# Mamba scan with a mixture of experts on one core: expert units start at other steps, the null matmuls go, rows and weights of a tile are loaded apart

## The chip, the cores and the metric

The kernel runs on one core of a Trainium2 chip. The metric is the device time in microseconds (us), lower is better. The engines are TensorE (PE, with its weight loads as PEld), VectorE (DVE), ScalarE (ACT), GpSimd (POOL) and SyncE (SP), which issues nearly all DMAs.

## The reference

Eight sequences of 1024 rows by 128 go through a bidirectional Mamba block, a layer norm, a mixture of experts (each row picks two of eight experts) and a second layer norm. All is float32.

```
xn = layernorm(x) * gamma + beta
for each direction:                       # forward, and on the reversed rows
    u, z = split(xn @ in_w.T); u = silu(causal_conv(u))          # 256 channels, 4 taps
    dt, B, C from u                                              # 16 states
    h[t] = exp(dt[t] * A) * h[t-1] + dt[t] * B[t] * u[t]         # the scan over 1024 steps
    y = (h . C + u * D) * silu(z);  out += y @ out_w.T
x = layernorm(x + (x + out_fwd + out_bwd))
top 2 of 8 experts by x @ Wg + bg, softmax of the two
per expert e: y_e = (silu(x @ W1[e] + b1) * (x @ W0[e] + b0)) @ W2[e] + b2
x = layernorm(x + sum of the two weighted y_e)
```

## The kernel before, in words

One list of events, ITERATION, is written for one sequence ("batch" here) and gone through for b = -2 to 11; an event with offset -1 belongs to the batch before, and so on, so that the work of several batches is mixed. Every engine takes its own events of this list in order, and semaphores hold it where data are missing. Each engine's program is therefore fixed.

A batch has 64 steps: 4 segments (2 directions by 2 chunks of 512 time steps) of 16 states. "Local step" is the place in the 16. In each step DVE makes one drive, `drive0` (L1142), and runs two scans (L1165), one for each half of the channels; ACT makes the decays (L766, L778, L784); the other half's drive comes from POOL (L995) on nine of 16 states, and on seven from ACT and four PE transposes (L797, L681: the "turned" states). POOL multiplies the states by C (L1006) and PE adds them up with eight transposes into `y_acc` (L600). A state ring of four and a ring of five row buffers (`rows_bc`, loaded by SP at L558) couple the engines: none can run more than a few steps ahead.

The null passes are in `sum_states` (L594): before PE waits for POOL's product of a step, it issues two bf16 matmuls of 512 columns with zero operands into `y_acc`. They add zero. They stand in 15 of the 16 steps of a segment.

FINISH and PREPARE place the tiles of the segment before and after on local steps: `u` (four taps, L630) on 0 and 1, `z` (L636) on 4 and 5, `xdbl`, `dt` and so on later; `turn` and `out` of the segment before on 2, 3 and 5. All PE tiles share three PSUM banks in turn, and a tile waits until the bank of the third tile before it has been emptied by ACT or DVE.

The experts: 23 tiles of 128 sorted rows make 12 units of two tiles (the last has one). UNIT_STARTS says at which step a unit begins: `g` tiles on its first two steps (bias L726, four matmuls L729), `fold` on the third (the down product of the unit before, L711 and L714, and the transposes of the next unit's rows, L720), the unit's `silu` on ACT (L836), `h` tiles on the next two, `hg` on DVE (L1187). Steps 64 and up lie in the next iteration. `tile_load` (L515) is SP's: rows, W1, bias, W0 and W2 of a tile, five DMAs on one semaphore, weights in a ring of four, W2, bias and rows in a ring of six. Units of the last batch, and the second half of the one before, run after the last scan. This stretch is called the tail here, and the steps before the first expert unit the head.

Two of ACT's function tables are in use: one holds Silu, the other Exp and Ln. After a silu of a unit ACT loads the Exp table again (L758), except where z's silu (`zsilu`, local step 7) follows at once.

The rows go back by 16 gathers on POOL (L1037), one per step from step 41, and `combine` (L1210) adds all 16 weighted blocks on DVE at step 58.

Of the kernel before, what the change touches and what calls it, by code (L numbers as in the profile page):

```python
# [14 lines left out]
P = 128  # L15
# [18 lines left out]
TILE_DMAS = 5  # L34
# [10 lines left out]
NULL_PASSES = 2  # L45
# [5 lines left out]
PREPARE = {0: ("u", 0), 1: ("u", 1), 4: ("z", 0), 5: ("z", 1), 8: ("xdbl", 0), 10: ("dt", 0), 11: ("dt", 1)}  # L51
# [5 lines left out]
OUT_COMBINE = 58  # L57
# [74 lines left out]
def slot_events(k):  # L132
# [50 lines left out]
    if k == OUT_COMBINE:  # L183
        events.append(("combine", -2))
# [5 lines left out]
    return events + ffn_slot(k, "tile_load") + ffn_slot(k, "y_store")  # L190
# [80 lines left out]

def tiles_in(u):
# [4 lines left out]
def build(nc, a, out):  # L277
# [4 lines left out]
    with ExitStack() as ctx:  # L282
# [6 lines left out]
        def sem(name):  # L289
# [30 lines left out]
        nulls = sb("nulls", [P, CH], BF16)  # L320
# [97 lines left out]
        chosen_ready, slots_ready, scattered, gathered, combined = (  # L418
            sem(n) for n in ("chosen_ready", "slots_ready", "scattered", "gathered", "combined"))
        tile_loaded = [sem(f"tile_loaded_{i}") for i in range(RING)]  # L420
# [4 lines left out]
        consts_ready, nulls_ready = sem("consts_ready"), sem("nulls_ready")  # L425
# [64 lines left out]

        def row(q, k):
            return (q * STEPS + k) % ROWS
# [8 lines left out]
        def _(sp):  # L501
# [13 lines left out]
            def tile_load(q, i):  # L515
# [3 lines left out]
                if i == 0:  # L519
                    sp.wait_ge(scattered, 16 * 2 * BLK * (q + 1))  # L520
                    sp.wait_ge(slots_ready, q + 1)
# [7 lines left out]
                sp.dma_start(xs[:, slot, :], x_sorted[q % 2][i * P:(i + 1) * P, :]).then_inc(tile_loaded[slot], 16)  # L529
                sp.dma_start(w1[:, at % W_RING, :], a["W1"][bass.ds(e, 1), :, :].rearrange("o d h -> d (o h)")).then_inc(tile_loaded[slot], 16)  # L530
                sp.dma_start(bias[:, slot, :], bias_rows[bass.ds(e, 1), :, :].rearrange("o r c -> r (o c)")).then_inc(tile_loaded[slot], 16)  # L531
# [833 lines left out]
```

## Time and profile before

| | us |
|---|---|
| median of 3 runs (lowest, highest) | 2746.88 (2745.79, 2747.82) |
| the profiled execution | 2745.54 |
| its span, first to last instruction | 2743.8 |
| the time around the span | 1.7 |
| mean granted TensorE clock, as a share of 2.4 GHz | 0.909 |

The page gives busy times of each engine and, in 40 slices of the span, the granted clock of TensorE (PEclk). The windows view gives the same for stretches that one chooses, the waits view says who waited for whom, and the timeline lists instructions by start time. In a timeline the duration of a matmul includes its way through the array, so what a matmul costs where PE is never idle is read from the start of one row to the start of the next.

### The profile page before, as it was taken

The page shows a single profiled execution, that of the slowest core. Times are in us where ns is not written, and L with a number is a line of the kernel's source. Part 1 is how long each engine was busy: PE and PEld are TensorE (multiplying, and loading weights), DVE is VectorE, ACT ScalarE, POOL GpSimd, SP SyncE. Part 2 cuts the span into 40 slices and gives each one's busy share as a digit, 9 for nine tenths or more (in the row PEclk, how much of TensorE's full clock was granted, in tenths as well). Part 3 has the DMA queues.
Part 4 walks back from the last instruction along what each step waited for, and adds up shares of the span by engine and source line. Part 5 has one row for each costly group of instructions (what it writes and reads, how often), then busy time and mean ns, then how long its engine had stood idle before and what let it go on. Part 6 is the DMA issues. An engine that isn't in the chain of part 4 may idle for free. (4 is left out here: it accounts for less than half of the span.)

```text
span 2743.8 us, 43340 instructions
## 1 busy us (share of the span) xinstructions
PE 2314.7 (84%) x13802; PEld 1684.4 (61%) x13802; DVE 2023.9 (74%) x2869; ACT 1958.7 (71%) x3540; POOL 1931.5 (70%) x1135
## 2 busy tenths in 40 slices
PE   4878677998989899888999899889989889878773
PEld 2555445766666666656666666666667666666563
DVE  3899986788778887688777887788877897783121
ACT  4878666787777777778777777778777777764442
POOL 2999688766877687865978678876879669782202
PEclk8999888999999999989999899999999999998986
DMA  4444335655565555655566555565556555655552
GB/s 137 159 149 164 111 126 180 204 187 172 187 200 188 171 194 194 191 181 172 185 200 196 180 175 185 188 207 175 173 185 209 170 179 180 208 182 154 163 148 68
DMA packets 325651, 478.54 MB, mean 174 GB/s; under 512 B 32024, under 2 KB 207408, under 8 KB 325424
## 3 DMA queue, kind: packets, MB, share of 16 engines
q1 hardware_dynamic: 317232, 458.97, 52.0%
q0 software_dynamic: 8192, 16.79, 1.9%
q8 instruction: 111, 1.82, 0.3%
q14 instruction: 116, 0.95, 0.1%
HBM read 445.82 MB, written 29.83 MB: 173 GB/s over the span
## 5 line engine op out<-in xcount | busy, mean ns | idle before, releaser
L1006 POOL TENSOR_TENSOR state<-state,rows_bc 128x1024 f32<-128x1024 f32 x512 | 1207.7, 2360 | 359.4 <-DVE last L1173 231.1
L600 PE MATMUL y_acc<-ident,state 128*128 128x128 f32 x4096 | 568.5, 285 | 79.4 <-POOL state L1006 79.3
L600 PEld LDWEIGHTS y_acc<-ident,state 128*128 128x128 f32 x4096 | 505.6, 148 | 205.1 <-POOL state L1006 115.2
L1165 DVE TENSOR_TENSOR_SCAN state<-decay,last,drive 128x512 f32<-128x512 f32 x400 | 497.7, 1272 | 71.5 <-DVE drive L1142 32.4
L1165 DVE TENSOR_TENSOR_SCAN state<-decay,drive 128x512 f32<-128x512 f32 x400 | 475.0, 1213 | 37.9 <-ACT decay L778 26.3
L729 PE MATMUL scratch<-xsT,w 128*128 128x128 f32 x2944 | 474.4, 310 | 0.0
L729 PEld LDWEIGHTS scratch<-xsT,w 128*128 128x128 f32 x2944 | 399.0, 210 | 102.1 <-issue 102.1
L995 POOL TENSOR_TENSOR drive<-dtu,rows_bc 128x512 f32<-128x512 f32 x288 | 367.6, 1276 | 94.3 <-DMA rows_bc<-bc_rows 72.7
L766 ACT ACTIVATE decay<-dt,a_neg 128x512 f32<-128x512 f32 x512 | 364.6, 713 | 5.5 <-POOL dt L1013 4.2
L1142 DVE TENSOR_TENSOR drive<-dtu,rows_bc 128x512 f32<-128x512 f32 x512 | 348.8, 681 | 16.2 <-DMA rows_bc<-bc_rows 13.2
L595 PE MATMUL y_acc<-nulls 128*128 128x512 bf16 x960 | 308.0, 405 | 0.0
L911 ACT ACTIVATE g_act<-scratch 128x512 f32<-128x512 f32 x184 | 109.6, 596 | 247.2 <-PE scratch L729 243.5
L797 ACT ACTIVATE drive_turned<-dtu_turned,b_turned 128x128 f32<-128x128 f32 x896 | 283.7, 390 | 0.0
L1187 DVE TENSOR_TENSOR hg<-scratch,g_act 128x512 f32<-128x512 f32 x184 | 125.1, 680 | 209.3 <-PE scratch L729 207.1
L1037 POOL DMA_INDIRECT y_back<-y_sorted,slots x128 | 125.1, 977 | 186.0 <-DMA y_sorted<-ys 155.7
L630 PE MATMUL scratch<-xnT,in_u 128*128 128x512 f32 x512 | 241.5, 616 | 0.5 <-ACT raw L927 0.5
L778 ACT ACTIVATE decay<-dt,a_neg 128x512 f32<-128x512 f32 x288 | 197.3, 685 | 48.7 <-DVE state L1165 48.7
L726 PE MATMUL scratch<-which,bias 12*128 12x512 bf16 x368 | 151.2, 411 | 83.9 <-DVE state L1165 53.7
L714 PE MATMUL scratch<-w,hg 128*128 128x128 f32 x1472 | 216.4, 291 | 0.0
L1165 DVE TENSOR_TENSOR_SCAN state<-turned_decay,last,scratch 128x512 f32<-128x512 f32 x112 | 141.4, 1262 | 96.1 <-PE scratch L681 96.1
L1165 DVE TENSOR_TENSOR_SCAN state<-turned_decay,scratch 128x512 f32<-128x512 f32 x112 | 134.7, 1203 | 92.6 <-PE scratch L681 92.6
L714 PEld LDWEIGHTS scratch<-w,hg 128*128 128x128 f32 x1472 | 181.1, 194 | 12.5
(148 smaller groups left out, 3168.7 us busy)
## 6 DMA issues: line engine op xcount, KB each, us to landing
rows_bc<-bc_rows SPq DMA_DIRECT2D x512, 512.0 KB, 4.4
w<-in_W SPq DMA_DIRECT2D x552, 256.0 KB
xs<-x_sorted SPq DMA_DIRECT2D x184, 64.0 KB
y_sorted<-ys SPq DMA_DIRECT2D x88, 128.0 KB, 3.7
xn<-in_x SPq DMA_DIRECT2D x8, 512.0 KB, 6.1
res<-in_x SPq DMA_DIRECT2D x8, 512.0 KB, 8.4
out<-x SPq DMA_DIRECT2D x8, 512.0 KB, 5.3
x_sorted<-y_back SPq DMA_DIRECT2D x2, 1472.0 KB, 9.1
```

What stands on the lines that cost most here:

```text
L595: pe.matmul(y_acc[:, 0:2, :].rearrange("p i e -> p (i e)"), nulls[:, 0:P], nulls[:], start=False, stop=False, skip_group_check=True)
L600: mm = pe.matmul(y_acc[:, i, h * P:(h + 1) * P], state[:, k % 4, h, i * P:(i + 1) * P], ident[:], start=False, stop=(n == N - 1), is_trans ...
L630: mm = pe.matmul(bank, in_u[:, d, t, i * P:(i + 1) * P], xnT[:, d, c * CH + t:c * CH + t + CH], start=(t == 0), stop=(t == TAPS - 1))
L714: mm = pe.matmul(rows, hg[:, t % 2, j * P:(j + 1) * P], w2[:, slot, j, :], start=False, stop=(j == HB - 1), skip_group_check=True)
L729: mm = pe.matmul(bank[:, j * P:(j + 1) * P], w[:, tile_index(q, s) % W_RING, j * P:(j + 1) * P], xsT[:, s // 2 % 2, s % 2, :], start=False ...
L766: act.activation(decay0[:, k % 4, :], dt[:, s % 2, 0, :], ACT.Exp, scale=a_neg[:, s // NC, 0, n:n + 1]).then_inc(decay0_ready, 1)
L778: act.activation(decay1[:], dt[:, s % 2, 1, :], ACT.Exp, scale=a_neg[:, s // NC, 1, n:n + 1]).then_inc(decay1_ready, 1)
L797: ins = act.activation(drive_turned[:, nth % 2, j, :], dtu_turned[:, s % 2, j, :], ACT.Copy, scale=b_turned[:, s % 2, j, n:n + 1])
L995: pool.tensor_tensor(drive1[:, nth % 2, :], dtu1[:, s % 2, :], rows_bc[:, row(q, k), 0, :], ALU.mult).then_inc(drive1_ready, 1)
L1006: pool.tensor_tensor(state[:, k % 4], state[:, k % 4], rows_bc[:, row(q, k), 1:2, :].to_broadcast([P, NH, CH]), ALU.mult).then_inc(product ...
L1142: dve.tensor_tensor(drive0[:], dtu0[:], rows_bc[:, row(q, k), 0, :], ALU.mult).then_inc(drive0_ready, 1)
L1165: dve.tensor_tensor_scan(state[:, k % 4, h, :], decay, drive, last[:, n, h:h + 1] if s % NC else 0.0, ALU.mult, ALU.add).then_inc(scan_rea ...
```

## The change

- UNIT_STARTS: units begin on local steps 7, 11 and 2 instead of 5, 10 and 15, so that no expert tile stands on local steps 0 and 1. The `z` tiles stand on 3 and 6 instead of 4 and 5.
- The null passes and their operand are gone.
- The rows of a tile (`xs_load`) are loaded apart from its weights, on the fourth and fifth step of the unit two before, with semaphores of their own; `fold` waits for rows only, and `g` for the weights.
- In the last batch the row buffers of the scan, free by then, serve as five more places for W1 and W0: nine instead of four.
- `combine` is cut in eight, one block of rows on every second step from 45, each waiting for its own two gathers, which now come in pairs from step 43.
- From b = 8 on (the tail) the Exp table is loaded before `root` and `ratio` instead of after each unit's silu.

```diff
-TILE_DMAS = 5
+W_DMAS = 4
...
-NULL_PASSES = 2
...
-PREPARE = {0: ("u", 0), 1: ("u", 1), 4: ("z", 0), 5: ("z", 1), 8: ("xdbl", 0), 10: ("dt", 0), 11: ("dt", 1)}
+PREPARE = {0: ("u", 0), 1: ("u", 1), 3: ("z", 0), 6: ("z", 1), 8: ("xdbl", 0), 10: ("dt", 0), 11: ("dt", 1)}
...
-OUT_COMBINE = 58
+COMBINE = {45 + 2 * i: i for i in range(BLK)}
...
-GATHER = {41 + i: i for i in range(2 * BLK)}
+GATHER = {43 + i: i for i in range(2 * BLK)}
...
-UNIT_STARTS = (37, 42, 47, 53, 58, 63, 69, 74, 79, 85, 90, 95)
-AROUND = (32,) + UNIT_STARTS + (100,)
+UNIT_STARTS = (39, 43, 50, 55, 59, 66, 71, 75, 82, 87, 91, 98)
+AROUND = (34,) + UNIT_STARTS + (101,)
...
+            ffn_at(start_of(u - 2) + 3 + j if u > 1 else start_of(-1) - 1 + 2 * u + j, "xs_load", 2 * u + j)
             ffn_at(start_of(u - 1) - 1 + j, "tile_load", 2 * u + j)
...
+def tile_weights():
+
+    used, places = {}, []
+    for q in range(B):
+        for i in range(TILES):
+            at = len(places)
+            nth = i % (ROWS + W_RING)
+            if q < B - 1:
+                place = at % W_RING
+            elif nth < ROWS:
+                place = W_RING + nth
+            else:
+                place = nth - ROWS
+            uses = used.setdefault(place, [])
+            places.append((place, len(uses), uses[-1] if uses else None))
+            uses.append(at)
+    return places
...
+            def xs_load(q, i):
...
+                if at >= RING:
+                    q0, i0 = divmod(at - RING, TILES)
+                    sp.wait_ge(scratch_ready, TILE_AT["fold", q0, i0 // 2 - 1] + 1)
+                sp.dma_start(xs[:, slot, :], x_sorted[q % 2][i * P:(i + 1) * P, :]).then_inc(xs_loaded[slot], 16)
...
-                if at >= W_RING:
-                    sp.wait_ge(scratch_ready, TILE_AT["h", *divmod(at - W_RING, TILES)] + 1)
+                if prior is not None:
+                    sp.wait_ge(scratch_ready, TILE_AT["h", *divmod(prior, TILES)] + 1)
+                elif place >= W_RING:
+                    sp.wait_ge(product_ready, B * STEPS)
...
-                else:
-                    for _ in range(NULL_PASSES):
-                        pe.matmul(y_acc[:, 0:2, :].rearrange("p i e -> p (i e)"), nulls[:, 0:P], nulls[:],
-                                  start=False, stop=False, skip_group_check=True)
...
-                            pe.wait_ge(tile_loaded[at % RING], 16 * TILE_DMAS * (at // RING + 1))
+                            pe.wait_ge(xs_loaded[at % RING], 16 * (at // RING + 1))
...
+                    if name == "g":
+                        place, nth_use, _ = W_PLACES[at]
+                        pe.wait_ge(w_loaded[place], 16 * W_DMAS * (nth_use + 1))
...
                     elif name == "silu":
                         silu(b + off, *arg)
-                        if follower[0] != "zsilu":
+                        if follower[0] != "zsilu" and b < B:
                             exp_ln_tables()
...
+            def combine(q, i):
+
+                dve.wait_ge(gathered[i], 16 * 2 * (q + 1))
+                link(dve.scalar_tensor_tensor(x1[:, q % 2, i, :], y_back[:, i, :], weight1[:, q % 2, i:i + 1],
+                                              x1[:, q % 2, i, :], ALU.mult, ALU.add))
+                ins = dve.scalar_tensor_tensor(x1[:, q % 2, i, :], y_back[:, BLK + i, :], weight2[:, q % 2, i:i + 1],
+                                               x1[:, q % 2, i, :], ALU.mult, ALU.add)
```

PE at the start of a segment, before: local steps 0 and 1, from the first `u` tile to the sum that opens step 2.

```order
L630 MATMUL scratch<-xnT,in_u 128x512 x4
L726 MATMUL scratch<-which,bias 128x512
L729 MATMUL scratch<-xsT,w 128x128 x4
L595 MATMUL y_acc<-nulls 128x512 x2
L600 MATMUL y_acc<-ident,state 128x128 x8
L630 MATMUL scratch<-xnT,in_u 128x512 x4
L711 MATMUL scratch<-bias,wide 128x128
L714 MATMUL scratch<-w,hg 128x128 x4
L711 MATMUL scratch<-bias,wide 128x128
L714 MATMUL scratch<-w,hg 128x128 x4
L720 MATMUL scratch<-ident,xs 128x128 x2
L590 MATMUL y_acc<-ident,du 128x128 x8
```

The same place after: the expert tile and the fold are gone from between the `u` tiles, and there is no null pass.

```order
L641 MATMUL y_acc<-ident,state 128x128 x8
L671 MATMUL scratch<-xnT,in_u 128x512 x4
L641 MATMUL y_acc<-ident,state 128x128 x8
L671 MATMUL scratch<-xnT,in_u 128x512 x4
L635 MATMUL y_acc<-ident,du 128x128 x8
```

ACT at local step 7, before: the unit's silu, z's silu and u's silu stand in one session between two table loads.

```order
L836 ACT_TABLE_LOAD
L836 ACTIVATE g_act<-g_act 128x1024
L842 ACTIVATE gate<-gate 128x1024
L845 ACTIVATE uc<-uc 128x1024
L758 ACT_TABLE_LOAD
L766 ACTIVATE decay0<-dt,a_neg 128x512
```

After: z's and u's silu have a session of their own at step 7, and the unit's silu one at step 9.

```order
L886 ACT_TABLE_LOAD
L886 ACTIVATE gate<-gate 128x1024
L889 ACTIVATE uc<-uc 128x1024
L802 ACT_TABLE_LOAD
...
L880 ACT_TABLE_LOAD
L880 ACTIVATE g_act<-g_act 128x1024
L802 ACT_TABLE_LOAD
```

SP for one tile of the last batch, before: the rows lead the tile's five DMAs.

```order
L528 TENSOR_LOAD expert
L529 DMA xs<-x_sorted_1 128x128
L530 DMA w1<-in_W1 128x512
L531 DMA bias<-bias_rows 12x384
L532 DMA w0<-in_W0 128x512
L533 DMA w2<-in_W2 128x4x128
```

After: the rows of two tiles come ahead, and W1 and W0 go to the row buffers.

```order
L554 DMA xs<-x_sorted_1 128x128 x2
L572 TENSOR_LOAD expert
L573 DMA rows_bc<-in_W1 128x512
L574 DMA bias<-bias_rows 12x384
L575 DMA rows_bc<-in_W0 128x512
L576 DMA w2<-in_W2 128x4x128
```

## Rows read from the trace of the kernel before

**Rows 1.** Page, parts 1 and 5: busy times, and the costliest group.

```profile
PE 2314.7 (84%) x13802; PEld 1684.4 (61%) x13802; DVE 2023.9 (74%) x2869; ACT 1958.7 (71%) x3540; POOL 1931.5 (70%) x1135
...
L1006 POOL TENSOR_TENSOR state<-state,rows_bc 128x1024 f32<-128x1024 f32 x512 | 1207.7, 2360 | 359.4 <-DVE last L1173 231.1 <-DVE state L1165 124.2
```

**Rows 2.** Windows: head (two), one full batch, tail; first line: columns.

```profile
core 0: us, PE busy (x) PEld busy (x) DVE busy (x) ACT busy (x) POOL busy (x), PEclk, DMA share, GB/s
62.00:297.00 235.00, 189.34 (x1034) 125.71 (x1035) 214.52 (x258) 181.82 (x345) 208.97 (x109) 0.91 0.41 143
297.00:434.00 137.00, 99.78 (x517) 69.56 (x516) 121.54 (x169) 95.92 (x188) 111.67 (x65) 0.84 0.39 132
...
1454.00:1772.00 318.00, 284.75 (x1727) 207.64 (x1726) 251.58 (x353) 242.01 (x440) 240.48 (x141) 0.92 0.58 186
...
2514.00:2706.00 192.00, 154.14 (x863) 117.35 (x861) 30.63 (x74) 88.73 (x120) 30.55 (x32) 0.87 0.52 151
```

**Rows 3.** Waits of one full batch, 1454 to 1772 us: total, times, longest.

```profile
PE scratch L642 <- ACT uc L845: 10.6, 4, 4.5
...
POOL state L1006 <- DVE last L1173: 33.7, 11, 5.0
...
DVE state L1165 <- PE scratch L681: 29.0, 8, 7.1
...
ACT g_act L911 <- PE scratch L729: 23.9, 21, 3.7
```

**Rows 4.** Timeline of PE, 1400 to 1500 us: start, duration, instruction.

```profile
1406.08 0.59 PE L595 MATMUL y_acc<-nulls 128*128 128x512 bf16 x2
1406.51 1.04 PE L600 MATMUL y_acc<-ident,state 128*128 128x128 f32 x8
...
1451.47 1.06 PE L595 MATMUL y_acc<-nulls 128*128 128x512 bf16 x2
1452.33 1.26 PE L600 MATMUL y_acc<-ident,state 128*128 128x128 f32 x8
...
1462.71 3.60 PE L630 MATMUL scratch<-xnT,in_u 128*128 128x512 f32 x8
1466.25 0.22 PE L711 MATMUL scratch<-bias,wide 12*128 12x128 bf16 x1
```

**Rows 5.** Timeline of ACT, 1410 to 1420 us.

```profile
1413.68 1.28 ACT L836 ACT_TABLE_LOAD   x1
```

**Rows 6.** Timeline of DVE, 1500 to 1512 us, and at the end of the span.

```profile
1503.87 5.55 DVE L1215 SCALAR_TENSOR_TENSOR x<-y_back,weight,x 128x128 f32<-128x128 f32 x16
...
2728.70 4.42 DVE L1215 SCALAR_TENSOR_TENSOR x<-y_back,weight,x 128x128 f32<-128x128 f32 x16 [25.35 <-DMA y_back<-y_sorted,slots]
```

**Rows 7.** Timeline of PE, 346.5 to 353.7 us.

```profile
347.40 1.91 PE L600 MATMUL y_acc<-ident,state 128*128 128x128 f32 x8
349.11 1.06 PE L681 MATMUL scratch<-ident,drive_turned 128*128 128x128 f32 x4
```

**Rows 8.** Windows there, columns as in the first windows group.

```profile
346.90:350.20 3.30, 3.30 (x15) 2.88 (x14) 2.96 (x4) 2.83 (x4) 3.30 (x3) 0.50 0.96 314
350.30:353.60 3.30, 1.28 (x10) 0.94 (x8) 3.09 (x7) 0.00 (x0) 1.76 (x1) 1.00 0.41 166
```

**Rows 9.** Timeline of DVE in the tail: first `hg` of two units, five units apart.

```profile
2637.39 0.69 DVE L1187 TENSOR_TENSOR hg<-scratch,g_act 128x512 f32<-128x512 f32 x1 [13.28 <-PE scratch L729]
...
2695.95 0.69 DVE L1187 TENSOR_TENSOR hg<-scratch,g_act 128x512 f32<-128x512 f32 x1 [7.24 <-PE scratch L729]
```

**Rows 10.** Timeline of PE in the tail: one unit, from its first `h` to the next.

```profile
2648.15 0.39 PE L726 MATMUL scratch<-which,bias 12*128 12x512 bf16 x1
...
2656.54 0.33 PE L720 MATMUL scratch<-ident,xs 128*128 128x128 f32 x1 [0.21 <-DMA w<-in_W]
2660.23 0.33 PE L720 MATMUL scratch<-ident,xs 128*128 128x128 f32 x1 [3.36 <-DMA w<-in_W]
2660.49 0.39 PE L726 MATMUL scratch<-which,bias 12*128 12x512 bf16 x1
```

More of the change, by code:

```diff
@@ L182, in slot_events @@
         events.append((ROUTE[k][0], -1, ROUTE[k][1]))
-    if k == OUT_COMBINE:
-        events.append(("combine", -2))
+    if k in COMBINE:
+        events.append(("combine", -2, COMBINE[k]))
     events += [e for e in NORMS.get(k, []) if e[0] != "root"]
@@ L189, in slot_events @@
         events.append(("scatter", -1, SCATTER[k]))
-    return events + ffn_slot(k, "tile_load") + ffn_slot(k, "y_store")
+    return events + ffn_slot(k, "xs_load") + ffn_slot(k, "tile_load") + ffn_slot(k, "y_store")
 ITERATION = [e for k in range(STEPS) for e in slot_events(k)]
@@ L417, in build @@
             sem(n) for n in ("x1_ready", "gap_ready", "ratio_ready", "comb_ready"))
-        chosen_ready, slots_ready, scattered, gathered, combined = (
-            sem(n) for n in ("chosen_ready", "slots_ready", "scattered", "gathered", "combined"))
-        tile_loaded = [sem(f"tile_loaded_{i}") for i in range(RING)]
+        chosen_ready, slots_ready, scattered, combined = (
+            sem(n) for n in ("chosen_ready", "slots_ready", "scattered", "combined"))
+        gathered = [sem(f"gathered_{i}") for i in range(BLK)]
+        xs_loaded = [sem(f"xs_loaded_{i}") for i in range(RING)]
+        w_loaded = [sem(f"w_loaded_{i}") for i in range(W_RING + ROWS)]
         y_stored = [sem(f"y_stored_{i}") for i in range(2)]
@@ L489, in tile_index, with w_of @@
             return q * TILES + i
+        def w_of(at, name):
+            place = W_PLACES[at][0]
+            if place < W_RING:
+                return (w1 if name == "g" else w0)[:, place, :]
+            return rows_bc[:, place - W_RING, 0 if name == "g" else 1, :]
         def row(q, k):
@@ L568, in _ @@
                         sp.dma_start(out_rows[q], x1[:, q % 2]).then_inc(stored, 16)
+                    elif name == "xs_load":
+                        xs_load(q, *arg)
                     elif name == "tile_load":
@@ L1053, in iteration @@
                         gather(b + off, *arg)
-            pool.memset(nulls[:], 0.0).then_inc(nulls_ready, 1)
             pool.memset(raw[:], 0.0).then_inc(consts_ready, 1)
@@ L1208, in take @@
                     slots_of(nth, q)
-            def combine(q):
-                dve.wait_ge(gathered, 16 * 2 * BLK * (q + 1))
-                for c, w in enumerate((weight1[:, q % 2], weight2[:, q % 2])):
-                    for i in range(BLK):
-                        ins = dve.scalar_tensor_tensor(x1[:, q % 2, i, :], y_back[:, c * BLK + i, :], w[:, i:i + 1],
-                                                       x1[:, q % 2, i, :], ALU.mult, ALU.add)
-                    if c == 0:
-                        link(ins)
-                ins.then_inc(combined, 1)
+            def combine(q, i):
[4 more added lines that the diff above has]
+                                               x1[:, q % 2, i, :], ALU.mult, ALU.add)
+                if i == BLK - 1:
+                    ins.then_inc(combined, 1)
+                else:
+                    link(ins)
             def slots_of(nth, q):
@@ L1312, in iteration @@
                     elif name == "combine":
-                        combine(q)
+                        combine(q, *arg)
                 if b == 0:
```

39 lines of the change are left out of this document (24 added, 15 removed).

## The prediction

> **What bounds the kernel now.** The page's busy times come first [rows 1]: PE is busy for 84% of the span, DVE, ACT and POOL for 70 to 74%. That is a mean over unlike stretches, so the windows are next [rows 2]. The head, where no expert runs beside the scan, has DVE busy for 214.5 of 235 us and PE for 189.3: DVE and POOL set the pace there. In a full batch (318 us, five such in a row) the order turns: PE is busy for 284.8 us, DVE for 251.6, ACT for 242.0, POOL for 240.5. PE is the fullest engine by 33 us, and the other three have some 70 us of air each. The waits of that batch say the same from the other side [rows 3]: DVE waits 29.0 us for the PE transposes of turned drives, ACT 23.9 us for expert tiles, while PE's own longest wait is 10.6 us for u's silu. POOL's 33.7 us behind DVE is the same delay handed on. So beside the experts the scan is bound by PE's queue, with little buffer between the engines. The tail is a third regime: 192 us in which DVE and POOL are nearly idle and PE, busy for 154 by its modelled ends, waits for weights.
>
> The sum below is made against the profiled execution, 2745.5 us, which lies 1.3 us below the median of the runs, 2746.9; nothing hangs on that difference. A measurement of this kernel can tell about 0.2%, 5.5 us, from no change.
>
> **The null passes go.** Where PE is never idle a pair costs the time from its start to the next row's: 0.43 us at the full clock, 0.86 us at the half [rows 4]. Expert units stand beside the scan from step 39 of the second batch to the last scan: 512 - 64 - 39 = 409 steps, and 15 of 16 have a pair, 383. The granted clock of 0.92 in a full batch [rows 2] means a sixth of the time at 1.2 GHz; I take 0.47 us as the mean pair, 180 us in all. Not each is on the path: PE is busy in 285 of 318 us, so I count nine tenths, **-165 us**. In the head PE waits for POOL and the pairs fill that wait: 0. The bounds: -190 if all counts; -60 if DVE, ACT and POOL take the bound after a third of it, since their air, 66 to 78 us a batch, is spread thinly over 64 steps.
>
> **Units move off the `u` tiles.** A `u` tile takes 3.54 us of PE (1462.71 to 1466.25) [rows 4]; before, local steps 0 and 1 held one each with an expert tile or a fold besides, now the `u` tile and the sum alone. DVE's wait of 29.0 us a batch for turned drives [rows 3] is the price of such crowded steps and of the null passes together. I take a quarter of it as this part's own, 7 us in each of 6.4 batches: **-45 us**. Bounds: 0, and -29 x 6.4 = -185, less what the first term has already taken. Moving `z` from 4 and 5 to 3 and 6 changes no count; it goes with this.
>
> **Two more table loads a segment.** Before, the unit's silu shared the session of `zsilu` at local step 7. Now it stands apart at step 9, so each of some 25.6 segments has two loads more, each 1.28 us [rows 5]: 66 us of ACT. What hides them is ACT's air of 76 us a batch [rows 2], most of it spent waiting for PE; if PE gets faster that cover shrinks, and then the decays behind the load are late for DVE. Half: **+33 us**, bounds 0 and +66.
>
> **`combine` in eight pieces.** In a full batch the 16 operations take 5.55 us in a row, and 4.42 us at the end of the span, where POOL is idle [rows 6]: 1.13 us per session, paid by its first operation. Eight sessions instead of one cost seven times that, 8 us of DVE in six batches, 47 us. DVE has 66 us of air a batch and each piece is short, so I count a third: **+15 us**, bounds -10 (one stop of 5.5 us is spread over 15 steps) and +47. The Trainium skill, "SBUF — State Buffer", section "SBUF: two separate sides", says that VectorE and GpSimd take a shared pair of ports as an exclusive lock for a whole instruction. By that rule each of a piece's two operations can be caught by a multiply of POOL (2.36 us each [rows 1]), so 16 stops, twice my 47 us; the row shows only the first caught, and I stay with it. The gathers start two steps later and come in the order of their use; their cost on POOL is the same 16.
>
> **SP.** The DMAs of a tile stay five. `xs_load` comes earlier in SP's queue and waits for a fold that lies a unit back, so `row_load` behind it is not held. `tile_load` now waits for an `h` tile of the same step where units are four steps apart (before: one step back); a `row_load` behind it could be late by an `h` tile and four issues. I cost it at nothing: SP is elsewhere held by POOL's products in the same steps.
>
> **The tail.** From 2637.39 to 2695.95 five units pass [rows 9]: 11.7 us each. PE's own work for one is 8.4 us, from 2648.15 to 2656.54 at the full clock, and then it waits 3.36 us for a tile's last weights before it may transpose that tile's rows [rows 10]. After, `fold` waits for rows only, and in the last batch the weights are asked for after the fold of two units back rather than after its `h`. I take 9.3 us, PE's work and some of the half clock: 16 units x 2.4 = -38 us. The table loads gone there are beside PE's work. The last `combine` overlaps the gathers save for its last block: 4.42 - 0.55 = -4. The unit that began on the scan's last step begins after it now: +4. Together **-38 us**; bounds -10 (11.1 us a unit, if the loads bind) and -55 (8.4 and no wait).
>
> **Sum:** -165 - 45 + 33 + 15 - 38 = -200, so 2745.5 - 200 = **2546 us**.
>
> **The rivals.** (A) *Others take the bound at once.* ACT with its added loads and DVE with the pieces are at once as full as PE: nulls -60, units 0, loads +33, pieces +15, tail -38, in all -50: **2695**. For it: busy times of 240 to 252 us in every other engine; against it: in the head the same engines reach 0.9 of the time with the same rings. (B) *PE was all of it.* Nulls -190, units -100, loads +10, pieces +5, tail -50, in all -325: **2420**. For it: the waits on PE are the longest of DVE and ACT; against it: in a third of the steps PE itself waits for u's silu or a bank.
>
> (C) *Slower: the clock falls.* Without the pairs PE idles more, and half-rate work makes everything behind it late. PE's work in a batch without nulls is about 230 us at the full clock (285 less 60 pairs and the half-rate excess), its waits 33 us. If a share h of the work runs at half rate, the batch takes 230(1+h)+33. The change loses once that passes 318 by the tail's gain spread over the batches, 38/6.4 = 6 us: at h = 0.27, which is 460h = 122 of 324 us at half rate, a granted clock of 0.81. At 0.80 (0.4 of the time, 460h = 0.4T) T is 329: +11 x 6.4 = +70 for the scan, +15 for the head, -38 for the tail, near **2790** before loads and pieces. The head already falls to 0.84 in its second half [rows 2]. Against it: pairs never stood in PE's long gaps, so the falls at those gaps are there today, and the experts fill the rest. And within 346.9 to 350.2 PE did nearly only transposes, at the half clock, and the granted clock was full right after [rows 7, 8]: steps that hold little else are not at half rate for that alone. The Trainium skill, "TensorE: Matmul & The Clock Gate", section "Part 4: PE-mode transpose", says that transposes do not bring TensorE to its higher level. By that rule PE would be at half rate wherever only state sums stand, and the time C's or above; the rows speak against it, and C keeps a small chance. (D) *The change undoes itself:* SP is held by the tighter `tile_load` and rows come late, and with A's losses the time stays within 0.2%.
>
> **How the numbers follow.** Forecast (2470 to 2625): 0.62. A: 0.2. B: 0.1. C: 0.05. D: 0.03. The range of 8 in 10 takes the forecast with its bounds and the nearer half of A and of B: 2450 to 2660. Faster by over 0.2%: 0.92; within 0.2%: 0.03; slower: 0.05.
>
> **What would show it.** Right: a full batch of 288 to 298 us, PE's busy time there down by 30 or more and no longer far above DVE's, DVE's wait for turned drives under 15 us, the granted clock at 0.9 or more, a tail unit of 9 to 10 us with `g`, not `fold`, waiting for weights. Wrong by A: DVE waiting for ACT's decays where today it waits for PE. Wrong by C: a clock of 0.8 in full batches. The first `combine` of each piece over 1 us would show the port's price; `hg` pairs still 11 us apart would show that loads bind the tail.

## The result, and the profile after

The changed kernel takes 2706.1 us (median of 4 runs, 2699.9 to 2720.1), the kernel before in the same comparison 2747.4: the ratio is 0.986, with a 95% interval of 0.982 to 0.990. It is faster by 39 us, where 200 were forecast, and lies above the range. The profiled execution is the longest of the four, 2720.1 us (span 2718.4); the profiles are read for where the time lies, the ratios for how much it is.

The page after, parts 1, 2 and 5, answers to [rows 1]:

```profile
PE 2187.4 (80%) x12842; PEld 1663.7 (61%) x12842; DVE 2134.3 (79%) x2869; ACT 1979.4 (73%) x3560; POOL 1930.9 (71%) x1134
...
PEclk8888777998899889888999889998888888888897
...
L1054 POOL TENSOR_TENSOR state<-state,rows_bc 128x1024 f32<-128x1024 f32 x512 | 1207.2, 2359 | 369.5 <-DVE last L1221 265.7
```

PE's share of the span fell from 84 to 80%, DVE's rose from 74 to 79%, POOL's multiplies are what they were. The granted clock has its lowest slices in the head; its mean over the span is 0.873, 0.909 before.

The windows after (head, its second half, one full batch, a piece of the tail) answer to [rows 2], with the same columns:

```profile
61.00:297.00 236.00, 176.49 (x899) 124.59 (x898) 209.96 (x253) 181.15 (x342) 207.10 (x109) 0.82 0.41 142
302.00:438.00 136.00, 95.46 (x465) 69.15 (x463) 119.72 (x169) 95.64 (x188) 110.83 (x64) 0.74 0.39 133
1542.00:1860.00 318.00, 263.53 (x1606) 200.97 (x1605) 270.07 (x353) 250.84 (x447) 241.12 (x141) 0.91 0.57 186
2530.00:2680.00 150.00, 143.45 (x901) 112.30 (x901) 34.78 (x91) 55.41 (x97) 30.64 (x32) 0.92 0.69 201
```

A full batch still takes 318 us. PE lost 21 us of work in it, and they became idle time. DVE gained 18.5 us of busy time without one instruction more (353 in both). The last scan ends at 2475.6 us before and at 2492.0 after, and what follows it takes 268 us before and 226 after. So the whole gain is the tail's, and the scan lost some 16 us in the profiled executions. The one after is 14 us above its median; as an estimate, with the same tail, the scan at the median is about as long as before.

The waits of that full batch after, answering to [rows 3]:

```profile
POOL state L1054 <- DVE last L1221: 37.6, 16, 5.2
POOL drive L1043 <- DMA rows_bc<-bc_rows: 20.1, 5, 5.8
...
DVE state L1213 <- PE scratch L722: 18.1, 8, 4.4
ACT decay L822 <- DVE state L1213: 17.9, 8, 4.9
...
DVE hg L1235 <- PE scratch L774: 13.4, 6, 5.4
...
PE scratch L752 <- DVE state L1213: 9.3, 3, 4.3
```

DVE waits 11 us less for turned drives than before, but longer for expert tiles (13.4 us, 7.2 before), and PE, ACT and POOL each have waits on DVE's scan. Nobody has taken PE's place: each engine is held by another for short stretches.

DVE's timeline after, 1490 to 1515 us, shows three pieces of `combine`; the row by itself is POOL's multiply beside the first piece:

```profile
1492.31 0.34 DVE L1261 SCALAR_TENSOR_TENSOR x<-y_back,weight,x 128x128 f32<-128x128 f32 x1
1492.68 3.02 DVE L1263 SCALAR_TENSOR_TENSOR x<-y_back,weight,x 128x128 f32<-128x128 f32 x1
...
1501.94 3.59 DVE L1261 SCALAR_TENSOR_TENSOR x<-y_back,weight,x 128x128 f32<-128x128 f32 x1
1505.57 0.35 DVE L1263 SCALAR_TENSOR_TENSOR x<-y_back,weight,x 128x128 f32<-128x128 f32 x1
...
1512.75 1.49 DVE L1261 SCALAR_TENSOR_TENSOR x<-y_back,weight,x 128x128 f32<-128x128 f32 x1
1514.28 0.35 DVE L1263 SCALAR_TENSOR_TENSOR x<-y_back,weight,x 128x128 f32<-128x128 f32 x1
```

```profile
1493.19 2.36 POOL L1054 TENSOR_TENSOR state<-state,rows_bc 128x1024 f32<-128x1024 f32 x1
```

An operation takes 0.35 us alone, 3.0 or 3.6 when it is stopped, and the second of a piece can be stopped too. What stops it shows in the ends: 54 of the 128 take over 0.6 us, 13 of them the second of a piece, and each ends 0.15 to 0.16 us after the end of an instruction of POOL (here at 1495.70 and 1495.55). The groups of DVE give the sum, after and then before:

```profile
L1261 DVE SCALAR_TENSOR_TENSOR x<-y_back,weight,x 128x128 f32<-128x128 f32 x64 | 84.1, 1315 | 21.1 <-DMA y_back<-y_sorted,slots 21.0
...
L1263 DVE SCALAR_TENSOR_TENSOR x<-y_back,weight,x 128x128 f32<-128x128 f32 x64 | 50.8, 794 | 2.3
```

```profile
L1215 DVE SCALAR_TENSOR_TENSOR x<-y_back,weight,x 128x128 f32<-128x128 f32 x128 | 45.4, 425 | 25.6 <-DMA y_back<-y_sorted,slots 25.3
```

134.9 us for 128 operations, where the kernel before has 45.4 us for the same 128.

In the tail DVE's first `hg` of units that follow one another answers to [rows 9]:

```profile
2546.64 0.69 DVE L1235 TENSOR_TENSOR hg<-scratch,g_act 128x512 f32<-128x512 f32 x1 [6.23 <-PE scratch L774]
...
2554.98 0.69 DVE L1235 TENSOR_TENSOR hg<-scratch,g_act 128x512 f32<-128x512 f32 x1 [6.23 <-PE scratch L774]
```

A unit takes 8.3 us, PE's own work, where it took 11.7. PE's waits in the tail before (2480 to 2743 us) and after (2492 to 2718):

```profile
PE scratch L720 <- DMA w<-in_W: 36.5, 20, 4.6
```

```profile
PE scratch L728 <- ACT x L870: 3.7, 1, 3.7
PE scratch L761 <- DMA xs<-x_sorted: 3.7, 1, 3.7
...
PE scratch L771 <- DMA w<-in_W: 1.9, 1, 1.9
```

### The profile page after: what moved, and what is told of

It reads as the page before. It is cut to its first block and busy times, and to the rows that moved or that the text cites. A ratio compares the mean times of both kernels' runs of the same rounds, so it can differ in the third digit from the quotient of the medians.

```text
span 2718.4 us, 41459 instructions
## 1 busy us (share of the span) xinstructions
PE 2187.4 (80%) x12842; PEld 1663.7 (61%) x12842; DVE 2134.3 (79%) x2869; ACT 1979.4 (73%) x3560; POOL 1930.9 (71%) x1134
## 5 line engine op out<-in xcount | busy, mean ns | idle before, releaser
L641 PE MATMUL y_acc<-ident,state 128*128 128x128 f32 x4096 | 606.4, 297 | 124.4 <-POOL state L1054 123.8
L641 PEld LDWEIGHTS y_acc<-ident,state 128*128 128x128 f32 x4096 | 527.1, 156 | 169.2 <-POOL state L1054 150.7
L774 PE MATMUL scratch<-xsT,w 128*128 128x128 f32 x2704 | 451.3, 317 | 0.0
L774 PEld LDWEIGHTS scratch<-xsT,w 128*128 128x128 f32 x2704 | 379.8, 217 | 99.3 <-issue 99.3
L1190 DVE TENSOR_TENSOR drive<-dtu,rows_bc 128x512 f32<-128x512 f32 x512 | 348.5, 681 | 11.7 <-DMA rows_bc<-bc_rows 8.8
L755 PE MATMUL scratch<-w,hg 128*128 128x128 f32 x1472 | 246.7, 318 | 0.0
L755 PEld LDWEIGHTS scratch<-w,hg 128*128 128x128 f32 x1472 | 208.4, 219 | 14.3
L722 PE MATMUL scratch<-ident,drive_turned 128*128 128x128 f32 x896 | 153.8, 299 | 68.2 <-ACT b_turned L941 43.6
L722 PEld LDWEIGHTS scratch<-ident,drive_turned 128*128 128x128 f32 x896 | 112.9, 153 | 133.3 <-issue 115.6
```

The source lines that it names most:

```text
L641: mm = pe.matmul(y_acc[:, i, h * P:(h + 1) * P], state[:, k % 4, h, i * P:(i + 1) * P], ident[:], start=False, stop=(n == N - 1), is_trans ...
L722: mm = pe.transpose(bank[:, j * P:(j + 1) * P], drive_turned[:, nth_turned % 2, j, :], ident[:])
L755: mm = pe.matmul(rows, hg[:, t % 2, j * P:(j + 1) * P], w2[:, slot, j, :], start=False, stop=(j == HB - 1), skip_group_check=True)
L774: mm = pe.matmul(bank[:, j * P:(j + 1) * P], w[:, j * P:(j + 1) * P], xsT[:, s // 2 % 2, s % 2, :], start=False, stop=(j == HB - 1), skip_ ...
L1190: dve.tensor_tensor(drive0[:], dtu0[:], rows_bc[:, row(q, k), 0, :], ALU.mult).then_inc(drive0_ready, 1)
```

## The experiments

e1 to e4 set three explanations against each other: *port* (the stops of `combine` ate the passes' gain), *clock* (it came back as work at the half clock) and *starts* (the units' new steps ate it). From e5 on there are two. *Throughput*, the prediction's: PE's sum of work bounds a full batch, so what is taken from PE comes off the time. *Order*: each engine has a fixed program and waits at fixed places of it; work that lies ahead of such a place is worth little. Ratios are to the kernel before, run beside each; where they are turned into us, 2749 us is taken for it.

**e1: the null passes alone**

```
-NULL_PASSES = 2
+NULL_PASSES = 0          # the kernel before, nothing else
```

> The kernel before with the null passes taken out and nothing else. Three theories on why the scan did not get shorter. Port: the eight combine sessions stop DVE (90 us in six batches against 10) and eat what the null passes gave; then this kernel, with one combine, shows the gain of the passes, 2600 to 2650 us. Clock: the time of a pass comes back as half-rate work (granted clock of a full batch below 0.92, head below 0.85); then 2735 to 2760 us. Starts: the new steps of the units cost the scan what the passes gave; then 2600 to 2650 us as with port.

2732.5 us, ratio 0.994 (0.992 to 0.996): -17 us, where -165 was forecast. That excludes port and starts, each of which wanted 2600 to 2650, and lies just below the range of clock. One full batch of it, as a window, and waits in it; the last two lines are PE's in the batch before, 1454 to 1772 us:

```profile
1440.00:1755.00 315.00, 264.02 (x1607) 199.40 (x1608) 253.03 (x354) 242.11 (x441) 242.55 (x142) 0.90 0.60 189
```

```profile
DVE state L1165 <- PE scratch L681: 28.2, 7, 7.5
...
PE scratch L726 <- DVE state L1165: 16.7, 6, 6.5
...
PE scratch L642 <- ACT uc L845: 14.0, 4, 5.4
...
PE scratch L681 <- ACT drive_turned L797: 7.6, 3, 3.5
```

```profile
PE scratch L726 <- DVE state L1165: 10.1, 3, 6.0
PE scratch L681 <- ACT drive_turned L797: 3.6, 3, 2.4
```

PE is busy 21 us less and the batch is 3 us shorter. DVE's wait for turned drives stays (28.2, 29.0 before). PE itself waits longer: for u's silu 14.0 (10.6 before), for DVE's scan ahead of a bank 16.7 (10.1 before), for ACT's part of a turned drive 7.6 (3.6 before). These three are 14 of the 18 us by which its idle time grew: it reaches the same places earlier and is held there. The clock has a part that no run separates: it fell from 0.92 to 0.90, and as an estimate 0.04 more of the 315 us at the half clock is 6 us of work at the full one.

**e2: the passes back into the changed kernel**

```
+                else:
+                    for _ in range(NULL_PASSES):      # 2
+                        pe.matmul(y_acc[:, 0:2, :].rearrange("p i e -> p (i e)"), nulls[:, 0:P], nulls[:],
+                                  start=False, stop=False, skip_group_check=True)
...
```

> The changed kernel with the two null passes a step put back. Port and starts: slower than the changed kernel by the passes' worth, 2770 us or more. Clock: within 15 us of the changed kernel's 2706 us, or faster, with the granted clock of a full batch back at 0.92 and of the head at 0.9.

2724.7 us, ratio 0.992 (0.989 to 0.995): 17 us more than the changed kernel. As far as the two intervals tell (some 13 us either way), the passes are worth the same with the new steps as with the old. They bring the clock back (0.90 in the first batch, 0.82 without) and the time rises all the same; clock had wanted it within 15 us or lower.

**e3: `combine` in one session again, new steps**

```
-                        combine(q, *arg)
+                        if b >= B:
+                            combine(q, *arg)
+                        elif arg[0] == BLK - 1:
+                            combine_all(q)           # 16 operations in a row, step 59
...
```

> The changed kernel with combine in one session at step 59 while the scan runs, in eight pieces only in the tail. Port: DVE's stops at combine fall from 90 to about 10 us and the time to 2640 to 2660 us. Clock and starts: DVE waits elsewhere instead, 2690 us or more.

2704.9 us, ratio 0.984 (0.981 to 0.987), not told apart from the changed kernel's (6 us by the ratios, 1 by the medians). In this order 90 us of added DVE time cost nothing that can be told from noise.

**e4 and e5: the old unit steps, with the pieces and without**

```
-PREPARE = {0: ("u", 0), 1: ("u", 1), 3: ("z", 0), 6: ("z", 1), 8: ("xdbl", 0), 10: ("dt", 0), 11: ("dt", 1)}
+PREPARE = {0: ("u", 0), 1: ("u", 1), 4: ("z", 0), 5: ("z", 1), 8: ("xdbl", 0), 10: ("dt", 0), 11: ("dt", 1)}
-UNIT_STARTS = (39, 43, 50, 55, 59, 66, 71, 75, 82, 87, 91, 98)
+UNIT_STARTS = (37, 42, 47, 53, 58, 63, 69, 74, 79, 85, 90, 95)
# e5: with the edit of e3 besides
```

> The changed kernel with the old steps of the units and of the z tiles (37, 42, 47 and so on; z on 4 and 5). Starts: 2600 to 2660 us. Port and clock: no faster than the changed kernel, 2700 to 2750 us, since the u tiles share their steps with expert tiles again.

> The changed kernel with the old steps of units and z, and one combine while the scan runs: so no null passes and the new tail alone against the kernel before. If the pieces of combine are what the scan lost with the old steps, the scan ends near 2458 us as without null passes in the kernel before, the tail is near 210 us, and the time is 2665 to 2680 us. If the pieces cost nothing there either (as they did with the new steps), it stays at 2710 to 2725 us.

e4: 2719.2 us, ratio 0.987 (0.983 to 0.991). e5: 2688.3, ratio 0.979 (0.976 to 0.981). With the old steps the pieces cost 24 us; with one session (e5 against e3) the new steps cost 14. Neither part gains anything, and e5, without them, beats both kernels.

Where the 14 us lie shows in the last scan, in e3 and then in e5:

```profile
2474.17 1.25 DVE L1213 TENSOR_TENSOR_SCAN state<-turned_decay,last,scratch 128x512 f32<-128x512 f32 x1
```

```profile
2470.25 1.25 DVE L1213 TENSOR_TENSOR_SCAN state<-turned_decay,last,scratch 128x512 f32<-128x512 f32 x1
```

The spans are 2701.1 and 2679.4 us, so the scan differs by 4 us and the tail by 18 (225.7 and 207.9). The four traces with the new steps (changed kernel, e2, e3, e8) have tails of 224 to 226 us, those of e4, e5, e6 and e10 with the old ones 208 to 211. The unit that began on the scan's last step begins after it now. e5 itself fell between its two ranges: the tail is as expected, but the scan ends 13 us later than in e1 (2458.3).

**e6 and e8: the turned drive ahead of a step's other tiles**

```
     tiles = []
+    if (k + 1) % N in TURNED:
+        tiles.append(("drv", 0, k + 1, 0))
     if local in FINISH:
...
-    if (k + 1) % N in TURNED:
-        tiles.append(("drv", 0, k + 1, 0))
```

> The kernel of e5 with the transposes of the turned drive put first among PE's tiles of each step. Order theory (PE's queue is held at fixed points, a bank that a scan frees or u's silu, and the turned drive stands behind them): DVE's wait for it falls from 28 us a batch to 12 or less and the time by 20 us or more against e5. Throughput theory (no engine has room any more): within 8 us of e5.

> The kernel of e3 (new steps, one combine) with the turned drive first among PE's tiles. Order theory: DVE's wait for it falls from 20 us a batch to 10 or less and the time by 12 us or more against 2705 us. Throughput theory: within 8 us of it.

On e5's steps (e6): 2681.1 us, ratio 0.975 (0.972 to 0.977), its interval overlapping e5's. On the new steps (e8): 2735.3, ratio 0.994 (0.993 to 0.996), 29 us worse than e3. The order theory had wanted 20 and 12 us less: both times it missed. DVE's waits from 1538 to 1852 us, about a batch, in e3 and then in e8:

```profile
DVE state L1213 <- PE scratch L722: 20.2, 11, 4.0
DVE hg L1235 <- PE scratch L774: 14.8, 8, 5.4
DVE state L1213 <- ACT decay L822: 8.4, 5, 2.7
```

```profile
DVE hg L1235 <- PE scratch L774: 28.1, 8, 6.2
DVE state L1213 <- ACT decay L822: 17.7, 8, 6.2
DVE state L1213 <- PE scratch L722: 5.9, 8, 2.6
```

The wait for which the order was changed is down to 5.9 us, and its time stands at the next tile that DVE needs from the same queue, and at a decay. The largest wait in a table is not the price of its cause.

**e7: four null passes in the kernel before**

```
-NULL_PASSES = 2
+NULL_PASSES = 4
```

> The kernel before with four null passes a step instead of two. Throughput theory of the prediction (PE is the bound beside the experts): at 0.43 to 0.5 us a further pair and nine tenths of 383 steps on the path, 145 to 175 us slower, near 2905 us. Order theory (passes lie mostly in waits that PE has anyway): 20 to 70 us slower, 2770 to 2820 us.

2816.7 us, ratio 1.024 (1.022 to 1.027): +67, within what the order theory gave. A full batch:

```profile
1490.00:1815.00 325.00, 301.31 (x1846) 215.22 (x1847) 252.35 (x353) 241.99 (x441) 241.88 (x141) 0.96 0.56 183
```

The second pair costs four times the first: PE is at 301 of 325 us now and has little idle time left to hide it in.

**e9 and e10: which part of the tail's change earns its gain**

```
# e9: e5 with the tail's table loads as before (and none ahead of `root` and `ratio`)
-                        if follower[0] != "zsilu" and b < B:
+                        if follower[0] != "zsilu":
...
# e10: e5 with four weight places in the last batch too
-            if q < B - 1:
+            if q < B:
                 place = at % W_RING
```

> The kernel of e5 (2688 us), with the table loads of the tail as in the kernel before: the Exp table again after every unit's silu, none ahead of root and ratio. That puts 30 table loads of 1.28 us back into ACT's tail, 38 us of work. If they lie beside PE's work, as the prediction counted them: 2685 to 2695. If ACT's order carries them to the next unit (ACT empties the banks that PE waits for): up to 38 us more, 2705 to 2726.

> The kernel of e5 (2688 us), with the weights of the last batch kept to the ring of four instead of nine places; rows are still loaded apart. If the added places earn the tail's gain, most of the tail's 55 us against the kernel before comes back: 2720 to 2745. If the earlier rows and the loads' new order earn it: within 10 us of 2688.

e9: 2694.6 us, ratio 0.979 (0.976 to 0.982); e10: 2681.1, ratio 0.974 (0.972 to 0.976). By these times neither the saved table loads nor the five added places earn anything that can be told. In the traces the tail is 219.0 us in e9 and 208.5 in e10, 207.9 in e5, so the saved loads may be worth up to 11 us there, and the places nothing. By elimination most of the tail's gain is the rows loaded apart, ahead of the weights: PE's 20 waits for `w` ahead of a transpose of rows (36.5 us) are what is gone. That part alone was not run.

**e11 and e12: less real work for PE, and for ACT**

```
# e11: e5, three of a tile's four matmuls left out, seven batches
-                    for j in range(HB):
+                    for j in range(HB if q == B - 1 else 1):
# e12: e5, the unit's silu an Exp, and no table load after it
-                act.activation(g_act[:, 0:n], g_act[:, 0:n], ACT.Silu)
+                act.activation(g_act[:, 0:n], g_act[:, 0:n], ACT.Silu if q == B - 1 else ACT.Exp)
...
```

> The kernel of e5 (2688 us), with three of the four matmuls of every g and h tile left out in the first seven batches (the expert's product is then short of three quarters of its columns' sums). A tile's four take 0.99 us on PE at the full clock, so 0.74 us goes from each of 46 tiles a batch: 34 us of PE's work in each full batch, 218 us in 6.4 batches beside the scan. If PE's sum of work bounds the full batch: the scan ends 150 to 210 us earlier, 2480 to 2540 in all. If it is the order of waits, as the null passes showed with a tenth: these tiles, unlike the passes, are waited for by ACT and DVE, so somewhat more than a tenth: 20 to 80 us, 2610 to 2670.

> The kernel of e5 (2688 us), with the unit's silu of the first seven batches replaced by Exp, which lies in the table that is loaded anyway (the experts' gate is then another function): 106 table loads fewer, 136 us of ACT's work, some 18 to 20 us in each full batch. If ACT's work is on the path as a whole: 100 to 135 us less, 2555 to 2590. If the order of waits bounds and ACT's chain shares are a fifth of it: 20 to 50 us less, 2640 to 2670. If nothing of it is on the path: 2680 to 2690.

e11: 2641.3 us, ratio 0.961 (0.959 to 0.962): -49 us for 218 us of PE's work at the full clock. e12: 2653.1, ratio 0.966 (0.963 to 0.968): -35 for 136 us of ACT's. A fifth and a quarter. A full batch of each (e11, then e12):

```profile
1530.00:1838.00 308.00, 251.73 (x1334) 181.48 (x1334) 254.12 (x354) 242.10 (x440) 241.91 (x141) 0.83 0.60 191
```

```profile
1530.00:1838.00 308.00, 256.35 (x1602) 194.09 (x1601) 252.25 (x353) 219.00 (x423) 241.46 (x140) 0.92 0.60 192
```

No engine is busy for more than 0.83 of either. In e11 PE has 273 instructions fewer than in e1's batch and is busy only 12 us less: the granted clock went from 0.90 to 0.83.

**e16: e11 with the two null passes back**

> The kernel of e11 (2641 us; three of the four matmuls of the g and h tiles left out in seven batches), with the two null passes of each step back. If the clock's fall to 0.83 took back what e11 had gained: the passes raise it to about 0.9 and the time falls by 10 us or more, below 2630. If the passes cost what they cost elsewhere, about 18 us: 2650 to 2665. If they now lie in idle time altogether: 2636 to 2650.

2628.9 us, ratio 0.954 (0.951 to 0.956), 12 us less by the medians and 19 by the ratios, and the clock is 0.89 in the same window. So here the passes pay, where in e1 and e2 they cost 17: it depends on what else PE does. The profiled executions show no shorter batch (308 to 312 us), so where the gain lies stays open.

**e13 to e15: the state ring**

```
-                    wait(dve, summed, q * STEPS + k - 3)
+                    wait(dve, summed, q * STEPS + k - STATES + 1)   # 5 in e13, 3 in e15
...
# W_RING = 3 in e13 and e14, for the room; the rest is e10
```

> The kernel of e10 (2681 us), with a state ring of five in place of four; the room comes from a weight ring of three in place of four (e14 does that alone, so e13 is read against e14). If the ring's depth holds the full batches: each shorter by 10 us or more, 65 us or more less than e14. If the waits inside a step hold them (the second decay's single buffer, the turned drives, the fixed order of each engine): within 15 us of e14.

> The kernel of e10 (2681 us), with a weight ring of three in place of four. The control for e13. Beside the scan a tile's weights are asked for a tile later, with room of some 13 us a tile: 0 to 15 us. In the tail, where tiles follow each other by about 5 us, weights may come late: 0 to 30 us. In all 2680 to 2725.

> The kernel of e10 (2681 us), with a state ring of three in place of four, nothing else. If the ring's depth is what couples the engines: over 100 us more, 2780 or above. If it is deep enough at three: within 30 us of 2681. Whatever e13 shows, this gives the price of one place on the other side.

e15 (three states): 2689.4 us, ratio 0.977 (0.975 to 0.979), not told apart from e10. One place less costs nothing that can be told, so a ring of four is not what couples the engines; a deeper one was not measured. e14, meant as a control, missed by far: 3518.8 us, ratio 1.277. POOL's waits there, 1600 to 2030 us, and then the longest of SP's queue:

```profile
POOL drive L1043 <- DMA rows_bc<-bc_rows: 173.2, 13, 21.8
POOL state L1054 <- DVE last L1221: 8.8, 7, 3.0
```

```profile
SPq L569 <- PE scratch L774: 231.7, 20, 23.0
```

With three places a `tile_load` waits for an `h` tile that PE reaches only some steps later, and the `row_load`s behind it in SP's queue wait with it: SP stands at such waits (L569) for 232 of 430 us, where e10 has 65 in the same stretch, and POOL lacks its rows for 173. e13 (3533.9 us) lies in the same regime, so it tells nothing of five states.

**e17 and e18: a second buffer for the decay, a fourth bank for PE**

```
-        decay1 = psum("decay1", [P, CH])
+        decay1 = sb("decay1", [P, 2, CH])        # e17, on e15
...
-BANKS = 3
+BANKS = 4                                        # e18, besides
```

> The kernel of e15 (2689 us, three states), with the second decay of the plain states in two buffers of SBUF in place of one bank of PSUM; the room comes from the fourth state. If the single buffer, for which ACT waits some 5 to 8 us in a full batch and DVE as long again for the decay, is a link of the path: 30 to 60 us less, 2630 to 2660. If not: 2680 to 2700; somewhat more if operands in SBUF are stopped by POOL where the bank was not.

> The kernel of e17, with four banks for PE's tiles in place of three (the bank that the second decay left). If the turn of three banks holds PE (its waits for u's silu, for turned drives and for DVE's scan ahead of a bank come to some 35 us in a full batch): 10 us or more a batch, at least 60 us less than e17. If the order of events holds it: within 20 us of e17.

e17: 2851.0 us, ratio 1.036 (1.031 to 1.041): 162 us worse than e15, where 30 to 60 less or no change was expected. DVE's scans in e15, and then in e17:

```profile
L1214 DVE TENSOR_TENSOR_SCAN state<-decay,last,drive 128x512 f32<-128x512 f32 x400 | 497.4, 1271 | 122.8 <-PE y_acc L642 65.1 <-DVE drive L1191 33.9 <-ACT decay L823 20.6
L1214 DVE TENSOR_TENSOR_SCAN state<-decay,drive 128x512 f32<-128x512 f32 x400 | 473.4, 1211 | 108.1 <-PE y_acc L642 77.0 <-ACT decay L823 22.9 <-POOL drive L1044 1.3
```

```profile
L1214 DVE TENSOR_TENSOR_SCAN state<-decay,last,drive 128x512 f32<-128x512 f32 x400 | 658.3, 1674 | 78.5 <-DVE drive L1191 34.0 <-PE y_acc L642 25.5 <-ACT decay L823 14.9
L1214 DVE TENSOR_TENSOR_SCAN state<-decay,drive 128x512 f32<-128x512 f32 x400 | 618.0, 1573 | 73.7 <-PE y_acc L642 55.6 <-ACT decay L823 10.7 <-POOL drive L1044 0.6
```

The waits shrank and the scans grew by 305 us (658.3 + 618.0 - 497.4 - 473.4). The groups mix two kinds. Taken apart in the trace, the 288 scans whose decay and drive now both lie in SBUF took 2.29 us on average (1.23 in e15), 221 of them over 1.5; the other 736, with one of the two in PSUM, took 1.28 at most in both kernels. Each of the 221 ends 1.08 to 1.09 us after the end of an instruction of POOL: the scan stood until POOL was done.

e18: 2788.7 us, ratio 1.015 (1.010 to 1.019), 59 us less than e17 and just about the 60 that would have spoken for the banks. A stretch of 316 us of it (a batch takes 326 there):

```profile
1530.00:1846.00 316.00, 256.78 (x1535) 193.38 (x1534) 291.77 (x347) 229.67 (x422) 254.57 (x135) 0.89 0.58 183
```

DVE is at 292 of 316 us there, full with stopped scans; still the fourth bank was worth 59 us. In this kernel the turn of three banks is thus one of the places that hold PE; what it holds where the scans are not stopped was not measured. A kernel that has four banks and keeps the decay out of SBUF was not tried: there is no bank left for it.

## Why the prediction was wrong

Four kernels in a row split the measured -39 us, each part being one kernel against the one ahead of it:

| part | forecast | measured | from |
|---|---|---|---|
| null passes | -165 | -17 | e1 |
| tail, rows apart, SP | -38 | -42 | e5 against e1 |
| units off the `u` tiles, two more loads a segment | -45 + 33 | +14 | e3 against e5 |
| `combine` in pieces | +15 | +6, within the noise (+24 on the old steps) | changed kernel against e3, e4 against e5 |

Their traces say in which stretch. The profiled executions lie 1 to 14 us off the medians, and that is in the scan's column; the tail differs by little between traces with the same steps.

| kernel | last scan ends | tail | its time against its median |
|---|---|---|---|
| before | 2475.6 | 268.2 | -1 |
| e1 | 2458.3 | 266.8 | -6 |
| e5 | 2471.5 | 207.9 | -7 |
| e3 | 2475.4 | 225.7 | -2 |
| changed | 2492.0 | 226.4 | +14 |

**The null passes: the step that failed** is "PE is busy in 285 of 318 us, so I count nine tenths". It counted a tenth. A busy share says how much of the time PE has work, not that the work behind a pair may start as soon as the pair is gone. The pairs stood ahead of the places where PE waits for u's silu, for a turned drive or for a bank, and their time became waiting there (e1). e2 repeats it, e7 shows the bend (17 us for the first pair, 67 for the second), and e11 shows that even matmuls whose results are waited for are worth a fifth. The smaller bound, -60, failed with it: it assumed that another engine would fill up first, and none did. That fixed waits hold PE is shown for these places; e6 and e8 show that the theory does not yet say what a change of the order gives.

**Units off the `u` tiles.** That DVE's wait for turned drives was the price of crowded steps was wrong: the new steps took it from 29.0 to 18.1 us and gained nothing, and e6 and e8 took it to about a third and moved it to `hg` and the decays. The +14 is the tail's: 18 us longer with the new steps, for which the forecast had +4, while the last scan ends within 4 us of where it did (e3, e5). The added table loads, +33 in the forecast, were not run alone; beside the scan no loss is left for them to explain, unless the steps gained as much.

**`combine`.** The forecast counted one stop of 1.13 us a piece, 47 us of DVE in all; measured are 89.5 us more (134.9 - 45.4). That a session pays once, by its first operation, could not be read from rows 6, which merge all sixteen. The Trainium skill, "SBUF — State Buffer", "SBUF: two separate sides", by whose exclusive lock both operations of a piece can be caught, was nearer, and the trace agrees (3.02 us for a second operation). What it cost in time depends on the order: 24 us on the old steps, next to nothing on the new ones.

**The tail** held in its mechanism: the unit takes 8.3 us, below the forecast's 9.3, and `fold` no longer waits for weights. That -42 meets -38 is partly luck. From e1 to e5 the tail is 59 us shorter and the scan ends 13 us later, for a reason that stays open; in the changed kernel the new steps take 18 us of the tail back. The added places had no part in it, the spared loads up to 11 us. **SP at nothing** did not quite hold: POOL waits 20.1 us a full batch for rows (9.4 before), and what that costs was not run. Most of it came with the new steps (POOL's multiplies for a drive wait 139.0 us for rows in all of e3, 70.6 in e5), and there the scan ends only 4 us later. That SP's queue has no room to spare shows in e14, rival D's mechanism at full size: 838 us against e10.

**The rivals.** The time came nearest to A (2695), but not for A's reason: DVE waits 5.9 us for ACT's decays (6.6 before), no more than it did, and still waits longest for PE. C's sign did not come in the full batches (0.91, 0.92 before). In the head the clock fell from 0.91 to 0.82 (0.85 in e1), and the first batch takes 241 us in place of 235; it stayed that near since DVE and POOL set the pace there. What C had right shows in e11: where real matmuls go, the clock falls to 0.83, and the passes that raise it to 0.89 give 12 to 19 us back (e16). By the Trainium skill, "TensorE: Matmul & The Clock Gate", "Part 4: PE-mode transpose", transposes do not bring the higher clock; the trace of the changed kernel does not agree:

```profile
228.00 1.97 PE L641 MATMUL y_acc<-ident,state 128*128 128x128 f32 x8 [2.67 <-POOL state L1054]
229.76 1.06 PE L716 MATMUL scratch<-ident,dtu 128*128 128x128 f32 x4
```

```profile
227.40:230.70 3.30, 2.70 (x12) 2.42 (x12) 3.06 (x6) 2.69 (x5) 3.22 (x4) 0.50 0.48 143
230.80:234.00 3.20, 1.14 (x10) 1.11 (x10) 3.00 (x4) 1.79 (x3) 3.20 (x2) 1.00 0.12 28
```

All twelve matmuls of the first stretch are transposes, at the half clock, and the next stretch has the full one; 391.2 to 394.5 us is the same. The prediction's own stretch for this (346.9 to 350.2 us) could not show it, since null passes stood at both of its ends. Against B it said that PE waits for u's silu or a bank in a third of the steps; its batch shows 17 waits of PE in all, in 64 steps, 4 of them for u's silu and 3 for a bank that a scan frees.

What holds a full batch at some 315 us is therefore no single engine's work (e1, e11, e12) and not the ring of states (e15). What is left is the fixed order of each engine's program against the others': shown where PE's waits grew in e1, and for the three banks in the kernel of e17 (e18). How much each place has in it stays open.

## What to carry to other kernels

Where engines take fixed turns, an engine that is busy for 0.9 of the time is not yet the bound: before counting work off it, look at what it will wait for next, and price one unit of work by doubling it and by taking it away, since the two differ (67 and 17 us here). A wait that an order is changed for can move to the next consumer of the same queue, as in e6 and e8; only the time tells. Load what is needed early apart from what is needed late: rows ahead of weights gave, by elimination, most of this change's gain. Look for a difference in the stretch where it lies before explaining it: the 14 us of the new steps were the tail's, not the scan's.

## What was not expected of the hardware

- A scan of 128x512 with decay and drive both in SBUF takes 2.29 us on average (longest 6.87) beside POOL's multiplies, and each of the 221 long ones ends 1.08 to 1.09 us after an instruction of POOL; with the decay in PSUM the same scans take 1.23, and none of 736 with one operand there was stopped (e17, e15).
- The same two null passes a step cost 17 us where PE's granted clock is 0.90 without them, and gave back 12 to 19 us where it is 0.83 (e1, e16).
- Twelve float32 transposes alone, at the half clock, were followed by the full clock (changed kernel, 227.4 and 391.2 us).
